# A decoder layer: attention weights turned two units at a time, deeper rings, and y accumulated by tile in PSUM

**Profiler page.** The page is one execution under the profiler, slowest core; times in us unless marked ns, Lnnn a source line. Parts: engine busy times, 40 slices in busy tenths (PEclk is TensorE's granted clock), DMA queues, the critical chain, the costliest instruction groups (busy, mean ns, idle before and its releaser), DMA issues.

```text
span 1056.4 us, 13323 instructions
## 1 busy us (share of the span) xinstructions
PE 613.5 (58%) x4392; PEld 286.5 (27%) x4392; DVE 650.6 (62%) x1195; ACT 550.3 (52%) x1179; POOL 400.5 (38%) x537
## 2 busy tenths in 40 slices
PE   1334655304674657854575575856475565846787
PEld 1121222102331222422232232423232232413333
DVE  6474665796555565697564665598483665588213
ACT  3266786323487775523377776442367777450420
POOL 5241222362452222655262222465253223374231
PEclk9775566656895565976796556976797556976798
DMA  8802545101005552102004554102002554000001
GB/s 231 182 1 52 98 88 84 40 0 41 1 0 81 96 91 55 41 8 72 1 1 61 96 91 76 31 10 70 10 1 45 95 90 92 1 1 20 20 1 40
DMA packets 151172, 55.82 MB, mean 53 GB/s; under 512 B 140352, under 2 KB 141760, under 8 KB 151104
## 3 DMA queue, kind: packets, MB, share of 16 engines
q1 hardware_dynamic: 146320, 46.45, 22.1%
q0 software_dynamic: 2480, 4.33, 2.3%
q10 hardware_dynamic: 2304, 4.20, 1.1%
HBM read 21.51 MB, written 4.19 MB: 24 GB/s over the span
## 4 chain that ended last, share of the span: by engine, by line
PE 25%; DVE 20%; issue 18%; DMA 14%; POOL 11%; ACT 11%; SPq 0%; POOLq 0%; ACTq 0%; DVEq 0%
DMA wide<-wide 12%; PE bank L968 11%; DVE neg_max L1118 5%; ACT wide L603 3%; PE bank L905 3%; PE turn_bank L843 2%; POOL wide L436 2%; PE score_bank L831 2%; PE bank L982 2%; POOL arena L440 2%; PE score_bank L809 2%; POOL arena L446 2%; DVE wide L1097 2%; DVE raw_max L1089 1%; POOL exp_bias L385 1%
## 5 line engine op out<-in xcount | busy, mean ns | idle before, releaser
L1118 DVE TENSOR_REDUCE neg_max<-score_bank 128x1 f32<-128x512 f32 x256 | 173.4, 686 | 139.3 <-PE score_bank L831 138.5
L603 ACT ACTIVATE wide<-score_bank,exp_bias,sc 128x512 int16<-128x512 f32 x256 | 199.6, 780 | 91.3 <-POOL exp_bias L385 76.4
L843 PE MATMUL turn_bank<-v_pair,wide 128*128 128x32 f16 x2048 | 96.6, 187 | 148.2 <-DMA wide<-wide 110.8
L385 POOL TENSOR_SCALAR exp_bias<-neg_max,sc 128x1 f32<-128x1 f32 x256 | 73.9, 289 | 271.7 <-DVE neg_max L1118 262.4
L843 PEld LDWEIGHTS turn_bank<-v_pair,wide 128*128 128x128 f16 x2048 | 78.2, 104 | 264.6 <-ACT rows L609 175.6
L982 PE MATMUL bank<-dT,hT 128*128 128x512 f16 x352 | 84.5, 404 | 47.1 <-DVE o_tile L1350 37.2
L968 PE MATMUL bank<-x2T,gT 128*128 128x512 f16 x352 | 95.0, 419 | 10.7 <-issue 7.0
L968 PE MATMUL bank<-x2T,uT 128*128 128x512 f16 x352 | 87.4, 393 | 6.9 <-DVE o_tile L1341 6.9
L488 POOL TENSOR_TENSOR hT<-o_tile,hT 128x512 f16<-128x512 f32 x44 | 51.3, 1166 | 83.9 <-ACT hT L720 83.9
L831 PE MATMUL score_bank<-kT,qT_even 128*128 128x512 f16 x128 | 70.3, 550 | 20.4 <-ACT wide L603 18.1
L1341 DVE SCALAR_TENSOR_TENSOR o_tile<-bank,us_n,o_tile 128x512 f32<-128x512 f32 x44 | 33.0, 749 | 74.1 <-POOL hT L488 54.7
(11 more groups left out here) (159 smaller groups left out, 1277.9 us busy)
## 6 DMA issues: line engine op xcount, KB each, us to landing
x_in<-x SPq DMA_DIRECT2D x4, 1024.0 KB, 5.5
arena<-wT SPq DMA_DIRECT2D x4, 1024.0 KB, 10.9
vT<-ctxT SPq DMA_DIRECT2D x4, 1024.0 KB, 5.5
wide<-wide SPq DMA_TRANSPOSE x256, 2.5
out<-o_tile ACTq DMA_DIRECT2D x16, 256.0 KB, 2.0
gT<-gateT POOLq DMA_DIRECT2D x1, 1408.0 KB, 10.3
uT<-upT POOLq DMA_DIRECT2D x1, 1408.0 KB, 18.4
dT<-downT POOLq DMA_DIRECT2D x1, 1408.0 KB, 29.8
```

The lines of the kernel that those rows point to most:

```text
L385: g.tensor_scalar(exp_bias[:, k % 4:k % 4 + 1], neg_max[:, k % 4:k % 4 + 1], sc[:, bass.ds(unit_index(i), 1)], LOG_QMAX, ALU.mult, ALU.add ...
L603: a.activation(w_int[:, k % 4, :], score_bank[:, k % 4, :], ACT.Exp, bias=exp_bias[:, k % 4:k % 4 + 1], scale=sc[:, at], accum_out=e_sum[: ...
L843: last = te.matmul(turn_bank[:, r, 0:HD], wT_int[:, head % SLOTS, c * P:(c + 1) * P], v_pair[:, c, head, half, :], start=(c == 0 and half ...
L1118: v.tensor_reduce(neg_max[:, k % 4:k % 4 + 1], score_bank[:, k % 4, :], AX.X, ALU.max, negate=True).then_inc(max_done, 1)
```

**Timings so far.**

| what | value |
|---|---|
| time, median of 3 runs | 1059.08 us (1055.87 to 1059.13) |
| the profiled execution | 1058.19 us, span 1056.4 us |
| busy over the span: PE / PEld / DVE / ACT / POOL | 613.5 / 286.5 / 650.6 / 550.3 / 400.5 us |
| mean granted TensorE clock | 0.725 of full |
| chain that ended last | PE 25%, DVE 20%, issue 18%, DMA 14%, POOL 11%, ACT 11% |
| its largest lines | DMA wide<-wide 12%, PE bank L968 11%, DVE neg_max L1118 5% |
| DMA transposes | 256, 2.5 us each from issue to landing |

**Computes.**

```python
def act_quant(x):          # 8-bit values by row, kept as floats
    scale = 127.0 / jnp.clip(jnp.max(jnp.abs(x), axis=-1, keepdims=True), EPS)
    return jnp.clip(jnp.round(x * scale), -128.0, 127.0) / scale

scores = jnp.einsum('bhtd,bhsd->bhts', q, k) * (1.0 / math.sqrt(D))
w = act_quant(jax.nn.softmax(scores, axis=-1))
y = act_quant(jnp.einsum('bhts,bhsd->bhtd', w, v))
y = y.transpose(0, 2, 1, 3).reshape(B, T, C)
y = act_quant(bit_linear(y, Wp))       # Wp rounded to -1, 0, 1
x = _layernorm(x + y)
```

**Modification.** A unit's weighed values go straight into their head's 32 columns of a PSUM bank that holds a whole tile (banks alternate by tile), and VectorE reads y from there; ScalarE's copies are gone. TensorE's lag goes from four units to seven, the ring of rounded weights from four units to six (in another SBUF buffer), the ring of turned weights from four to eight. One DMA transpose takes two neighbouring units. The steps that quantise and project a tile come two to three units later. Loops over `Unit(t, i)` become plain loops, and one preload of ScalarE's table goes.

```diff
-T_LAG, V_LAG = 4, 5
+T_LAG = 7
-SLOTS = 4
+ROUNDED, TURNED = 6, 8
-PROJECT_STEPS = 12
+PROJECT_END = 24
...
-        w_int = wide[:, 0:2, :]...
-        w_turned = wide[:, 2:4, :]...
+        w_int = rows[:, 0:ROUNDED // 2, :]...
+        w_turned = wide[:, 0:TURNED // 2, :]...
+        def turn_of(n):
+            return weights_turned[n % TURNED // 2], 16 * (n // TURNED + 1)
...
-            def turn_weights(n):
-                sp.wait_ge(exp_done, n + 1)
-                if n >= SLOTS:
-                    sp.wait_ge(weighed, n - SLOTS + 1)
-                sp.dma_start_transpose(w_turned[:, n % SLOTS, :].rearrange("p (c q) -> p c q", q=P),
-                                       w_int[:, n % SLOTS, :]).then_inc(weights_turned[n % SLOTS], 16)
+            def turn_weights(m):
+                sp.wait_ge(exp_done, 2 * m + 2)
+                if m >= TURNED // 2:
+                    sp.wait_ge(weighed, 2 * m - TURNED + 2)
+                to, of = 2 * m % TURNED, 2 * m % ROUNDED
+                sp.dma_start_transpose(w_turned[:, to:to + 2, :].rearrange("p s (c q) -> p (s c) q", q=P),
+                                       w_int[:, of:of + 2, :].rearrange("p s c -> p (s c)")).then_inc(weights_turned[to // 2], 16)
...
             # ScalarE
             def unit(b, i):
-                if due(number(b, i) - 3):
-                    act.wait_ge(weights_turned[k % SLOTS], slot_turns(b, i) * 16)
+                if n >= ROUNDED:
+                    act.wait_ge(*turn_of(n - ROUNDED))
-            def copy_y(b, i):
-                act.wait_ge(weighed, number(b, i) + 1)
-                a.copy(y_raw[:, bass.ds(unit_index(i), 1), :]..., turn_bank[:, ring(i) % 2, 0:HD]).then_inc(y_copied, 1)
...
             # TensorE
             def weigh(b, i):
-                if due(number(b, i) - 1):
-                    pe.wait_ge(y_copied, number(b, i) - 1)
-                pe.wait_ge(weights_turned[head % SLOTS], (slot_turns(b, i) + 1) * 16)
+                t, head = i // H, i % H
+                if head == 0 and t >= 2:
+                    pe.wait_ge(y_scaled_done, b * NT + t - 1)
+                pe.wait_ge(*turn_of(number(b, i)))
...
-                        last = te.matmul(turn_bank[:, r, 0:HD], wT_int[:, head % SLOTS, c * P:(c + 1) * P],
+                        last = te.matmul(turn_bank[:, t % 2, head * HD:(head + 1) * HD],
+                                         wT_int[:, number(b, i) % TURNED, c * P:(c + 1) * P], v_pair[:, c, head, half, :],
...
-                for i in range(UNITS, UNITS + T_LAG + 2):
-                    if i < UNITS + T_LAG:
-                        weigh(b, i - T_LAG)
-                    project(b, NT - 2, i - UNITS + H)
+                for i in range(UNITS - T_LAG, UNITS):
+                    weigh(b, i)
+                for step in range(H, PROJECT_END):
+                    project(b, NT - 2, step)
                 pe.wait_ge(exp_done, (b + 1) * UNITS)
                 pe.wait_ge(z_shifted, (b + 1) * NT - 1)
                 ffn_slice(b - 1, SLICES_A)
...
-                if step in (13, 15):
+                if step in (16, 18):            # transposes of y
-                if step in (17, 18, 19, 20):
+                if step in (20, 21, 22, 23):    # its product with Wp
...
             # VectorE
-                y = y_raw[:, bass.ds(t * H, H), :]
+                y = turn_bank[:, t % 2, :].rearrange("p (h d) -> p h d", d=HD)
-                if step == 6.5:
-                    dve.wait_ge(y_copied, b * UNITS + (t + 1) * H)
+                if step == 9:
+                    dve.wait_ge(weighed, b * UNITS + (t + 1) * H)
```

More of the change, by code:

```diff
@@ L109, in decoder_layer @@
         xT = rows[:, 3, :].bitcast(F16).rearrange("p (s c) -> p s c", s=2)
-        y_raw = rows[:].rearrange("p k (q d) -> p (k q) d", d=HD)
         raw_max = sb("raw_max", [P, 3 * H])
@@ L117, in decoder_layer @@
         scaled = wide[:].rearrange("p (s w) c -> p s (w c)", s=2)
-        w_int = wide[:, 0:2, :].bitcast(I16).rearrange("p a (s c) -> p (a s) c", s=2)
-        w_turned = wide[:, 2:4, :].bitcast(I16).rearrange("p a (s c) -> p (a s) c", s=2)
-        wT_int = wide[:, 2:4, :].bitcast(F16).rearrange("p a (s c) -> p (a s) c", s=2)
+        w_int = rows[:, 0:ROUNDED // 2, :].bitcast(I16).rearrange("p a (s c) -> p (a s) c", s=2)
+        w_turned = wide[:, 0:TURNED // 2, :].bitcast(I16).rearrange("p a (s c) -> p (a s) c", s=2)
+        wT_int = wide[:, 0:TURNED // 2, :].bitcast(F16).rearrange("p a (s c) -> p (a s) c", s=2)
         kv_val = arena[:, 10:12, :].rearrange("p k c -> p (k c)")
@@ L204, in decoder_layer @@
         weighed = sem("weighed")
-        y_copied = sem("y_copied")
         y_scaled_done = sem("y_scaled_done")
@@ L253, in decoder_layer @@
         out_stored = [sem(f"out_stored{i}") for i in range(2)]
-        weights_turned = [sem(f"weights_turned{i}") for i in range(SLOTS)]
+        weights_turned = [sem(f"weights_turned{i}") for i in range(TURNED // 2)]
         xd = x.rearrange("b (t p) c -> p (b t) c", p=P)
@@ L304, in _ @@
             sp.dma_start(vT[:], cd[:, 0:NC, :]).then_inc(ctx_loaded, 16)
-            def turn_weights(n):
-                sp.wait_ge(exp_done, n + 1)
-                if n >= SLOTS:
-                    sp.wait_ge(weighed, n - SLOTS + 1)
-                sp.dma_start_transpose(w_turned[:, n % SLOTS, :].rearrange("p (c q) -> p c q", q=P),
-                                       w_int[:, n % SLOTS, :]).then_inc(weights_turned[n % SLOTS], 16)
+            def turn_weights(m):
[5 more added lines that the diff above has]
+                                       w_int[:, of:of + 2, :].rearrange("p s c -> p (s c)")).then_inc(weights_turned[to // 2], 16)
             for b in range(B):
-                for i in range(UNITS):
-                    turn_weights(b * UNITS + i)
+                for m in range(UNITS // 2):
+                    turn_weights(b * (UNITS // 2) + m)
                 if b + 1 < B:
@@ L393, in attention @@
             def attention(b):
-                for i in range(2 * H):
+                for i in range(UNITS):
                     slot(b, i)
-                for t in range(2, NT):
-                    for i in range(H):
-                        slot(b, Unit(t, i))
                 add_x(b, 0)
@@ L402, in attention @@
                 ffn_slice(b - 1, SLICES_A)
-                project(b, NT - 1, 12)
+                project(b, NT - 1, 15)
                 root(0, b * 2 * NT + 1, 1)
@@ L418, in project @@
                     return
-                if step == 12:
+                if step == 15:
                     pool.wait_ge(y_high_ready, n + 1)
@@ L597, in unit @@
             def unit(b, i):
-                k = ring(i)
-                at = bass.ds(unit_index(i), 1)
-                act.wait_ge(bias_done, number(b, i) + 1)
-                if due(number(b, i) - 3):
-                    act.wait_ge(weights_turned[k % SLOTS], slot_turns(b, i) * 16)
-                a.activation(w_int[:, k % 4, :], score_bank[:, k % 4, :], ACT.Exp, bias=exp_bias[:, k % 4:k % 4 + 1],
-                             scale=sc[:, at], accum_out=e_sum[:, at]).then_inc(exp_done, 1)
-            def copy_y(b, i):
-                act.wait_ge(weighed, number(b, i) + 1)
-                a.copy(y_raw[:, bass.ds(unit_index(i), 1), :].rearrange("p a d -> p (a d)"),
-                       turn_bank[:, ring(i) % 2, 0:HD]).then_inc(y_copied, 1)
+                n = number(b, i)
+                k = i % 4
+                act.wait_ge(bias_done, n + 1)
+                if n >= ROUNDED:
+                    act.wait_ge(*turn_of(n - ROUNDED))
+                a.activation(w_int[:, n % ROUNDED, :], score_bank[:, k, :], ACT.Exp, bias=exp_bias[:, k:k + 1],
+                             scale=sc[:, i:i + 1], accum_out=e_sum[:, i:i + 1]).then_inc(exp_done, 1)
             def slot(b, i):
-                if not (isinstance(i, int) and i < V_LAG):
-                    copy_y(b, before(i, V_LAG))
                 project(b, tile_of(i) - 1, ring(i))
@@ L619, in attention @@
             def attention(b):
-                for i in range(2 * H):
+                for i in range(UNITS):
                     slot(b, i)
[L622 to L628, removed]
+                project(b, NT - 2, 18)
+                project(b, NT - 2, 24)
                 silu_gate(b - 1, SLICES_A)
-                project(b, NT - 1, 9)
+                project(b, NT - 1, 12)
                 hidden_high(b - 1, SLICES_A)
                 silu_gate(b - 1, SLICES_A + 1)
-                project(b, NT - 1, 11)
+                project(b, NT - 1, 14)
                 hidden_high(b - 1, SLICES_A + 1)
-                project(b, NT - 1, 15)
+                project(b, NT - 1, 18)
                 silu_gate(b - 1, SLICES_A + 2)
                 hidden_high(b - 1, SLICES_A + 2)
-                project(b, NT - 1, 21)
+                project(b, NT - 1, 24)
                 silu_gate(b - 1, SLICES_A + 3)
@@ L648, in project @@
```

(89 more changed lines are left out.)

**Estimate beforehand.** The prediction took SyncE's transposing queue to bound attention. It summed 1059 - 82 (faster units) + 22 (longer tails) = 999 us, and said 1010 us, 8 times in 10 between 982 and 1042.

**After the run.** New time over old: 0.9345, so faster.

| | before | after |
|---|---|---|
| time, median of 4 runs each | 1057.55 us | 988.82 us (986.05 to 992.01) |
| span of the profiled execution | 1056.4 us | 984.2 us |
| mean granted TensorE clock | 0.725 | 0.753 |
| attention, first to last exponential, batches 0 to 3 | 88.8, 88.6, 89.7, 89.5 us | 66.4, 69.1, 65.3, 66.9 us |
| everything between these stretches and behind them | 609.7 us | 625.1 us |

The ratio is 0.9345 (95% interval 0.9307 to 0.9383): 69 us less. The last three rows cut the profiled execution at the starts of the first and the last exponential of each batch, and they add up to the span but for rounding. The four attention stretches lost 356.6 - 267.6 = 89.0 us, and the rest gave 16.8 us back: 72.2 us, which is the difference of the spans. Each stretch has 63 steps from unit to unit, so a unit went from 356.6/252 = 1.415 us to 267.6/252 = 1.062 us.

The account below looks back on a forecast made before the run.

Parts of the forecast that it names:

- Attention is held by the transposing queue, at 1.22 us per unit or more: Attention stage: each DMA transpose occupies SyncE's queue for 1.217 us, so issue alone sets a floor of 1.22 us per unit.
- One issue of the longer transpose costs about 1.9 us: SyncE's queue: issuing one 128x1024 transpose was taken as likeliest near 1.9 us, though no row showed it.
- both ends: Bounds for issuing one 128x1024 transpose: 1.22 us if all fixed, 2.43 us if all by size.
- the sum of 999 us: Whole kernel: 1059 us before, less 82 us gained in attention, plus 22 us of longer tails.
- the dear end: Longer transpose's issue at its upper bound: a unit takes 1.26 us, 49 us are gained, the time is 1032 us.
- No other resource needs more than about 1 us, so a unit goes from 1.45 to 1.13 us: 82 us gained: Attention stage: resources need at most about 1 us per unit, 1.13 us with jitter; over 256 units 82 us come back.
- allowance for jitter: Attention stage: what lifted the predicted time per unit from about 1 us to 1.13 us.
- The change removes ScalarE's copies and lets seven units be in flight: Attention stage: removing copies of 11.0 us per 62 units leaves ScalarE 0.90 us per unit; seven units can be in flight.
- The longer tail costs 5.5 us a batch, 22 us in all: After each batch's last unit: tile 2's y transposes, copy and half its matmuls move behind the last weighing, delaying feed-forward slices.
- The strongest way to the other side, a unit that stays at 1.40 us: Attention: transpose costs over twice, or waits move to VectorE's bursts; 13 us gained, 22 lost, 1068 us; chance of slower 0.07.

**Why the prediction was right.**

The kernel went from 1057.6 to 988.8 us, and the forecast was 1010 us, within 982 to 1042. The main cause of the gain is that the queue which issues the DMA transposes stopped setting the pace. Before, it took one transpose every 1.31 us, one for each of the 64 units of a batch, and a unit took 1.415 us; with two units in each transpose the queue needs 0.66 us per unit, and a unit takes 1.062 us. Three findings show that the number of issues was the bound. With one transpose per unit again and all else of the change kept, the kernel took 1062.6 us. With the pairs kept and a small transpose of 128x128 issued behind each, it took 1064.7 us. And the durations: 1.22 us for the issue of 128x512, 1.232 us for 128x1024, 1.24 us for 128x128.

The pairs need the longer lag beside them: with pairs but TensorE five units behind in place of seven the kernel took 1041.9 us, 17 us less than before.

The steps, one by one:

- **Attention is held by the transposing queue, at 1.22 us per unit or more.** Right, and the bound was mis-sized. I took the duration of the issue alone; from start to start it is 1.31 us. So the floor was nearer to the 1.415 us measured per unit than I said, and 21 issues of over 1.5 us account for 0.06 us more per unit. In the run without pairs this mis-sizing and a backlog behind each batch's last exponential made the loss 74 us where I had expected 40 us.
- **One issue of the longer transpose costs about 1.9 us.** This is the step that was wrong. It costs 1.232 us, all but independent of its size. I had said that no row shows it, took a value between both ends, and even then moved the sum of 999 us up to 1010 us for the dear end. The Trainium skill, page "DMA: Bandwidth & Descriptors", section "Rules for kernel authors", says to coalesce many small transfers into one large one, since under 64 KB one pays mostly overhead. The runs go further: one unit's transpose moves 128 KB, and yet doubling it changed the issue by 0.01 us; what was saved is the time of the issuing queue, 1.23 us an issue.
- **No other resource needs more than about 1 us, so a unit goes from 1.45 to 1.13 us: 82 us gained.** Both ends were too high. The 1.45 us divided 62 units into a window of 90 us that holds more than their steps; from start to start it was 1.415 us. A unit then takes 1.062 us and not 1.13 us, and 89.0 us are gained. From 1.415 us, the forecast 1.13 us would have given only 72 us, so that the 82 us came as near as they did is in part luck: one error made up for some of the other. The 1.13 us rested on an allowance for jitter that no row gave. ScalarE is busy 56.6 of 68 us and the DMA engines have a share of 0.72. What sets the remaining time per unit was not isolated.
- **The change removes ScalarE's copies and lets seven units be in flight.** Both help, but fully only with the pairs. With one transpose per unit, the deeper rings took 20 us off the attention stretches and gave 9 us back in the drain behind them. With pairs, going from a lag of five to seven brought 53 us (1041.9 to 988.8). Beside single transposes in shallow rings the copies' end brought at most 9 us in the attention stretches, and the whole kernel took 1067.1 us; beside pairs in deep rings it brought 28 us (1016.4 us with copies back, where TensorE is seen waiting for them). The parts are not a sum: neither the pairs nor the depth nor the copies gives its share while another bound stands.
- **The longer tail costs 5.5 us a batch, 22 us in all.** The mechanism was right. In the three batches with a feed-forward slice there, the slice starts 4.6, 5.4 and 5.0 us later behind the last exponential; the first batch has none, and 16.8 us in all were lost outside the attention stretches. With tile 2's last projection steps put between the last weighings the kernel took 972.3 us, and the time outside those stretches fell by 15.8 us, to within 1.0 us of what it was before. So nearly all of what was given back is these steps' place in TensorE's order, and 972 us is what the change is worth without it.
- **The strongest way to the other side, a unit that stays at 1.40 us**, did not come: neither did the longer transpose cost twice, nor did VectorE's bursts take the gain.

**What to carry to other kernels.**

When many small DMAs of one kind leave one queue, measure the distance between the starts of two issues, not only the duration of one or the landing. Here it was constant at 1.31 us and equalled the pace of the consumer, and a small extra issue behind each pair told the number of issues from their data as the bound. A larger transfer per issue was then the remedy. Give the ring and the lag the extra units that a batch of two needs in the same change, and count the loop exactly (weighing p frees the scoring of p + lag + 1). And when a lag grows, look at what stood behind the last unit: work that was hidden between the last waits has to be put between them again.

A second issuing queue for half the transposes was not tried: the Trainium skill, page "DMA: Bandwidth & Descriptors", section "Silent corruption: two transposing streams in flight at once", says that two streams which both transpose can silently corrupt each other when they are in flight together. No run here shows it.

**What the runs showed of the hardware.**

The issue of a DMA transpose took 1.22 us of the queue for 128x512, 1.232 us for 128x1024 and 1.24 us for 128x128, so eight times the data changed it by nothing that matters. The landing grew from 2.5 us to 3.1 us when the data doubled (medians). From start to start, single transposes of 128x512 stood 1.31 us apart also where nothing but the queue was left to wait for. In each of the eight kernels some issues took longer, the longest 2.0 to 2.5 us (22 of 256 over 1.5 us before, 6 of 128 after); what holds those was not looked into.
